# Convolution, attention and experts on one core: masked quarter products, and a Gram matrix from tokens times inverse variance

### What is the reference?

```
x = x + conv(group_norm(x))      # involution: 7x7 taps per pixel and group of 16 channels, then wp
t = tokens(x)                    # 4 x 256 tokens of 64 channels
t = t + attn(layer_norm(t))      # 2 x 8 heads; per head and sample:
                                 #   A = (e Wq)^T (e Wk), normalised over its 64 x 64 entries,
                                 #   softmax over rows, A (e Wv)^T, then Wo
t = t + ffn(layer_norm(t))       # router picks 2 of 8 experts per sample, gelu MLP, layer norm
```

### Which lines change?

It does these things:

1. Products by quarters: four matmuls of 32 rows and 64 columns in place of two of 64 rows and 128 columns. The output of a tile has 256 columns. A row still holds one foreign group beside its own; two columns of ones and zeros (part_of) pick the right one: ScalarE takes the first group times mask 0, VectorE the second times mask 1 plus the first half. The result is whole, so the projection is one matmul (wpb).
2. On ScalarE three first halves stand ahead of the first copy of a sum.
3. VectorE takes the statistics straight from PSUM. It adds eps and inverts the variance; no root is needed. ts = (t - mean) / (var + eps), the left half by VectorE and the right one by GpSimd, and gram = t^T ts. That equals e^T e up to the mean of t on one side, which is removed by centring the weights: cen = I - blk * 64 (GpSimd), wqz = cen wq and wkz = cen wkm (TensorE).
4. e itself is made later, by GpSimd from ts and the roots, and its transposes stand in the place of the warm-up matmul "softmax". CHUNKS changes with it: wqz and wkz come ahead of gram, eT behind o1.
5. The warm-up count norm1 is 2 instead of 3.

```diff
-WARM = {"start": 7, "stats": 2, "bands": 1, "norm1": 3, "gram": 1, "scores": 1,
+WARM = {"start": 7, "stats": 2, "bands": 1, "norm1": 2, "gram": 1, "scores": 1,
-    ("gram", "V"), ("eT", "A"), ("gq0", "V"), ("gq1", "A"), ("gm", "V"), ("attn0", "V"), ("attn1", "V"), ("rows", "A"), ("avar", "A"),
-    ("o0", "O"), ("o1", "O"), ("v00", "V"), ("v01", "V"), ("v10", "V"), ("v11", "V"), ("m", "V"), ("o2", "O"), ("o3", "O"),
+    ("wqz", "A"), ("wkz", "V"), ("gram", "V"), ("gq0", "V"), ("gq1", "A"), ("gm", "V"), ("attn0", "V"), ("attn1", "V"), ("rows", "A"), ("avar", "A"),
+    ("o0", "O"), ("o1", "O"), ("eT", "A"), ("v00", "V"), ("v01", "V"), ("v10", "V"), ("v11", "V"), ("m", "V"), ("o2", "O"), ("o3", "O"),
...
+            pool.tensor_scalar(cen[:, :], blk, -float(C), None, ALU.mult).then_inc(made["centring"], 1)
+            pool.wait_ge(made["centring"], 1)
+            pool.tensor_tensor(cen[:, :], cen[:, :], ident, ALU.add).then_inc(made["centring"], 1)
...
+            for i in range(NQ):
+                wait_read(pool, f"t{i}")
+                pool.wait_ge(made["e_inverse"], i + 1)
+                j = 2 * i + 1
+                pool.tensor_scalar(ts[:, j, :], t[:, j, :], norms["e"][1][:, j, 0:1], evr[:, j:j + 1], ALU.subtract, ALU.mult).then_inc(made["scaled_inputs_g"], 1)
...
+            pool.wait_ge(made["input_roots"], 1)
+            pool.tensor_tensor(e[:, :, :], ts[:, :, :], norms["e"][2][:, :].unsqueeze(2).to_broadcast([P, NT, C]), ALU.mult).then_inc(made["e"], 1)
...
+            def first_half(i):
+                wait_chunk(act, f"d{i}")
+                act.activation(dhalf[:, i, :].rearrange("p (h w) -> p h w", h=8), product_half(i, 0), ACT.Copy, scale=part_of[:, 0:1]).then_inc(made["half_products"], 1)
+            first_half(0)
+            first_half(1)
+            first_half(2)
+            read_input(0)
+            first_half(3)
...
+            def second_half(i):
+                dve.wait_ge(made["half_products"], i + 1)
+                dve.scalar_tensor_tensor(dsb[:, i, :].rearrange("p (h w) -> p h w", h=8), product_half(i, 1), part_of[:, 1:2],
+                                         dhalf[:, i, :].rearrange("p (h w) -> p h w", h=8), ALU.mult, ALU.add).then_inc(read_v, 1)
...
+                    for quad in range(P // QUAD):
+                        l, g = divmod(quad * GPAIR, G)
+                        r = slice(quad * QUAD, (quad + 1) * QUAD)
+                        ins = mm(dst[r, j * C:(j + 1) * C], xw[:, t_, q, r], wt[:, l, t_, q, :, g:g + GPAIR, :])
...
-                for g in range(GPAIR):
-                    ins = mm(bank(f"t{i}")[:, 0:P], dsb[:, g, t_, 8 * s:8 * s + 8, :], wpg[:, g, :, :], False, g == GPAIR - 1)
+                ins = mm(bank(f"t{i}")[:, 0:P], dsb[:, i, :], wpb[:, :, :], False, True)
...
+            mm(begin("wqz"), cen[:, :], wq[:, :]).then_inc(written, 1)
+            mm(begin("wkz")[:, 0:HEADS * 2], cen[:, :], wkm[:, :, :]).then_inc(written, 1)
...
-                last = mm(gram_[:, t_ * P:(t_ + 1) * P], e[:, 2 * i:2 * i + 2, :], e[:, 2 * i:2 * i + 2, :], s == 0, s == NS - 1)
-                ins = pe.transpose(eT_[:, i * P:(i + 1) * P], e[:, 2 * i:2 * i + 2, :], ident)
+                ins = mm(dst[:, t_ * P:(t_ + 1) * P], t[:, 2 * i:2 * i + 2, :], ts[:, 2 * i:2 * i + 2, :], s == 0, s == NS - 1)
...
-            keep_warm("v00", WARM["softmax"])
+            dst = begin("eT")
+            pe.wait_ge(made["e"], 1)
+            for i in range(NQ):
+                ins = pe.transpose(dst[:, i * P:(i + 1) * P], e[:, 2 * i:2 * i + 2, :], ident)
```

More of the change, by code:

```diff
@@ L173, in build @@
         wt = sb("wt", [P, 2, BH, HP, 2, G, W])
-        dsb = sb("dsb", [P, GPAIR, BH, H, W])
+        dhalf = sb("dhalf", [P, NQ, P])
+        dsb = sb("dsb", [P, NQ, P])
         t = sb("t", [P, NT, C])
+        ts = sb("ts", [P, NT, C])
+        ev = sb("ev", [P, NT])
+        evr = sb("evr", [P, NT])
+        cen = sb("cen", [P, P])
+        wqz = sb("wqz", [P, HEADS * C])
+        wkz = sb("wkz", [P, HEADS, 2])
         e = sb("e", [P, NT, C])
@@ L271, in involution_reads, with product_half @@
                          src.rearrange("p (w r q) -> p q r w", w=8, r=2)).then_inc(read, 1)
[L273 to L282, removed]
+        def product_half(i, g):
+            return bank(f"d{i}")[:, 0:2 * P].rearrange("p (h g w) -> p g h w", h=8, g=GPAIR)[:, g, :, :]
         def choice(eng, b):
@@ L462, in _ @@
             involution_reads(act, copy, [c for c, r in CHUNKS[INDEX["x0"]:INDEX["w7"] + 1] if r == "A"], read_a)
[L465 to L473, removed]
+            def first_half(i):
+                act.wait_ge(dma["const"], 16)
+                wait_chunk(act, f"d{i}")
[5 more added lines that the diff above has]
+            first_half(3)
+            read_input(1)
+            read_input(2)
+            read_input(3)
+            wait_chunk(act, "wqz")
+            copy(wqz[:, :], bank("wqz")).then_inc(read_a, 1)
             act.wait_ge(const["gram"], 1)
@@ L492, in _ @@
             act.preload_act_table(ACT.Sqrt)
+            wait_chunk(act, "eT")
+            copy(eT[:, :, :], bank("eT")).then_inc(read_a, 1)
             act.wait_ge(const["m"], 1)
@@ new lines, in input_variance, with input_inverse, input_scale @@
+            def input_variance(i):
+                dve.wait_ge(made["e_var"], i + 1)
+                dve.tensor_scalar(ev[:, 2 * i:2 * i + 2], norms["e"][1][:, 2 * i:2 * i + 2, 1], EPS, None, ALU.add).then_inc(made["input_variances"], 1)
+            def input_inverse(i):
+                dve.wait_ge(made["input_variances"], i + 1)
+                dve.reciprocal(evr[:, 2 * i:2 * i + 2], ev[:, 2 * i:2 * i + 2]).then_inc(made["e_inverse"], 1)
+            def input_scale(i):
+                j = 2 * i
+                wait_read(dve, f"t{i}")
+                dve.wait_ge(made["e_inverse"], i + 1)
+                dve.tensor_scalar(ts[:, j, :], t[:, j, :], norms["e"][1][:, j, 0:1], evr[:, j:j + 1], ALU.subtract, ALU.mult).then_inc(made["scaled_inputs"], 1)
@@ new lines, in _ @@
+            second_half(0)
+            second_half(1)
+            input_stats(0)
+            second_half(2)
+            input_moments(0)
+            input_stats(1)
+            input_variance(0)
+            second_half(3)
+            input_inverse(0)
+            input_moments(1)
+            input_stats(2)
+            input_scale(0)
+            input_variance(1)
+            input_moments(2)
+            input_inverse(1)
+            input_stats(3)
+            input_variance(2)
+            input_moments(3)
@@ L693, in _ @@
+            input_inverse(2)
+            input_variance(3)
+            input_scale(1)
+            input_inverse(3)
+            input_scale(2)
+            input_scale(3)
+            wait_chunk(dve, "wkz")
+            dve.tensor_copy(wkz[:, :, :], bank("wkz")[:, 0:HEADS * 2].rearrange("p (h l) -> p h l", l=2)).then_inc(read_v, 1)
             dve.wait_ge(const["gram"], 1)
```

86 lines of the change are left out of this document (40 added, 46 removed).

### What does the profiler show before the change?

How to read it: one execution, slowest core, us unless ns; L and a number is a source line. 1 busy time by engine, 2 the same in 40 slices (tenths; PEclk the granted TensorE clock), 3 DMA queues, 4 the chain that set the end, 5 groups by cost and what they waited for, 6 DMA issues and landing times.

```text
span 66.0 us, 1702 instructions
## 1 busy us (share of the span) xinstructions
PE 53.9 (82%) x587; PEld 37.2 (56%) x587; DVE 40.1 (61%) x177; ACT 37.2 (56%) x88; POOL 17.6 (27%) x47
## 2 busy tenths in 40 slices
PE   2998998999999498799989859999889497993310
PEld 1323464997888384289946645969334267960100
DVE  3888945979888966322439181594274483359940
ACT  0713397283459764523729931589956659615800
POOL 6997080000587000000000000000003579970000
PEclk9999999999999999999999999999999999999975
DMA  0899994980000000000000000000000000000022
GB/s 0 214 380 258 199 307 118 240 124 5 0 0 10 5 0 0 0 0 0 0 10 0 0 0 0 5 10 0 0 0 0 0 0 5 5 0 0 0 79 79
DMA packets 5528, 3.39 MB, mean 51 GB/s; under 512 B 2896, under 2 KB 5072, under 8 KB 5520
## 3 DMA queue, kind: packets, MB, share of 16 engines
q1 hardware_dynamic: 5056, 2.59, 17.2%
q10 hardware_dynamic: 288, 0.44, 1.9%
q0 software_dynamic: 176, 0.27, 1.2%
HBM read 3.03 MB, written 0.26 MB: 50 GB/s over the span
## 4 chain that ended last, share of the span: by engine, by line
PE 33%; DVE 21%; ACT 16%; issue 9%; POOL 8%; DMA 5%; POOLq 4%; DVEq 0%
PE ps L803 31%; DMA xg<-in_x 5%; ACT dsb L419 3%; ACT f L432 2%; ACT L506 2%; POOLq L286 2%; ACT e_sd L425 2%; PE ps L838 2%; DVE f_st L572 2%; ACT t L419 2%; DVE e_st L572 2%; POOL w1s L296 1%; POOL b2t L403 1%; POOL b2t L401 1%; POOLq L116 1%
## 5 line engine op out<-in xcount | busy, mean ns | idle before, releaser
L803 PE MATMUL ps<-zeros 128*128 128x512 bf16 x61 | 18.9, 422 | 2.0 <-DVE zeros L614 1.2
L803 PEld LDWEIGHTS ps<-zeros 128*128 128x128 bf16 x61 | 5.9, 106 | 7.6 <-issue 2.2
L296 POOL COPY w1s<-fw 64x128 f32 x4 | 1.1, 295 | 30.2 <-DVE pick L748 29.5
L803 PE MATMUL ps<-wt,xw 128*64 128x128 f32 x64 | 4.5, 279 | 0.1
L803 PE MATMUL ps<-w2s,h 128*128 128x64 f32 x32 | 3.8, 276 | 0.6 <-POOL w2s L394 0.6
L803 PEld LDWEIGHTS ps<-w2s,h 128*128 128x128 f32 x32 | 3.6, 192 | 1.0 <-ACT h L526 1.0
L419 ACT ACTIVATE dsb<-ps 32x256 f32<-32x256 f32 x8 | 3.0, 376 | 2.0 <-PE ps L803 1.8
L803 PEld LDWEIGHTS ps<-wt,xw 128*64 128x64 f32 x64 | 3.5, 136 | 0.7 <-issue 0.3
L526 ACT ACTIVATE h<-ps,b1s 128x256 f32<-128x256 f32 x8 | 3.1, 480 | 1.1 <-PE ps L803 1.1
L803 PE MATMUL ps<-wpg,dsb 128*128 128x128 f32 x16 | 2.8, 298 | 1.2 <-ACT dsb L419 1.1
L803 PEld LDWEIGHTS ps<-yc,taps 128*128 128x128 bf16 x128 | 3.3, 96 | 0.6 <-issue 0.6
(11 more groups left out here) (186 smaller groups left out, 126.8 us busy)
## 6 DMA issues: line engine op xcount, KB each, us to landing
fw<-in_L_ffn_W SPq DMA_DIRECT2D x3, 256.0 KB, 4.5
wvT<-in_wvT SPq DMA_DIRECT2D x1, 260.0 KB, 4.1
xg<-in_x ACTq DMA_DIRECT2D x1, 256.0 KB, 3.3
x<-in_x SPq DMA_DIRECT2D x1, 256.0 KB, 3.8
wq<-in_L_attn_Wq SPq DMA_DIRECT2D x2, 128.0 KB, 4.1
wk<-in_L_attn_Wk SPq DMA_DIRECT2D x2, 128.0 KB, 4.4
fb<-in_L_ffn_b POOLq DMA_DIRECT2D x1, 256.0 KB, 4.4
out<-res SPq DMA_DIRECT2D x2, 128.0 KB, 1.7
```

The costliest lines, as they stand in the source:

```text
L296: eng.tensor_copy(w1s[r, t_, k, :].unsqueeze(1), fw1[r, bass.ds(mine[k], 1), :]).then_inc(copied, 1)
L803: return pe.matmul(dst, lhsT, rhs, start=start, stop=stop)
```

### How fast was the old version?

| | us |
|---|---|
| median of 3 runs | 69.5 |
| lowest, highest | 69.14, 70.42 |
| the profiled execution | 68.09 |
| its span, first to last instruction | 66.0 |
| TensorE busy | 53.9 |
| VectorE busy | 40.1 |
| ScalarE busy | 37.2 |
| GpSimd busy | 17.6 |

### What was predicted before the run?

No engine was taken to bind, but a relay over ScalarE and VectorE ahead of gq. gq -3.0, transposes +0.1 and o2's bank +0.3 gave -2.6 us, from 69.5 to 66.9 us, range 66.0 to 68.5.

### What happened to the run time?

New time over old: 0.964, so faster.

| | before | after |
|---|---|---|
| median (lowest to highest, runs), timed side by side | 69.32 (68.36 to 70.42, 4) | 66.31 (66.16 to 67.78, 4) |
| ratio, 95% interval | | 0.964 [0.954, 0.974] |

A forecast was written before the change was run, and what follows sets the result against it.

The forecast's parts named there:

- The bound: Whole kernel: no engine binds but a relay; first gq matmul at 28.10 us is the mark, 3.0 earlier (bounds 2.4 to 3.3).
- Products: TensorE, each tile: 32 records 0.015 us apart, 0.48 us instead of 0.87; other bound 0.025 apart, 0.80 us, no gain.
- The stall in the first tile: TensorE, product 0: a stall of 0.32 us may stay; product ends near 17.2, or 16.8.
- Evictions and statistics: ScalarE half 0.37 us, then VectorE half 0.284; statistics read from PSUM at the price of SBUF, so the 0.28 copy goes.
- GpSimd: Its queue is the new limit: cen tensor_scalar 0.35 us, scalings 0.30 each (bounds 0.24 and 0.44), ending at 23.3 with VectorE.
- rival 2: GpSimd's scalings bind, deciding from 0.5 us each; at 0.8 us each the sum is -1.3, 68.2 us; chance 0.15.
- The mis-sized step: Start of the first gq matmul on TensorE: 25.1 us instead of 28.10, so -3.0 us.
- the forecast's own fast bound: Start of gq: -3.3 us if GpSimd is fast and only the warm-up steps between Gram products count.
- Two costs behind it: After gq: four transposes before the value products +0.1 us (0 to 0.2); o2 waiting for o0's bank +0.3 (0 to 0.4).
- The sum: Whole kernel: -3.0 + 0.1 + 0.3 = -2.6 us; 65.5 on the trace, 66.9 on the median of 69.5.
- rival 3: TensorE's clock falls from 1.0 to 0.5 by 28 us and stays, some 5 us more, 71.9; chance 0.05.
- The signs: Forecast fails if a GpSimd scaling exceeds 0.5 us, product records are 0.025 apart, or clock is under 1.0 before 60 us.

The follow-up runs named there:

- e8: Changed kernel's new products with the norm, Gram path and bank list of the kernel before; 68.50 us, ratio 1.000 to the kernel before.
- e5: Changed kernel with the three loads of the experts' weights held back until the third projected sum; 66.43 us, ratio 0.968 to the kernel before.
- e6: Changed kernel with three edits: experts' loads late, cen early and wqc behind the scalings on GpSimd, eT in avar's bank; 64.84 us, 0.946 of before.
- e2: Changed kernel with GpSimd's two cen instructions moved ahead of wkm and wqc behind the four scalings; 66.44 us, ratio 0.970 to the kernel before.
- e3: Changed kernel with the output sums' banks as before (eT in avar's bank, wkz through gm's); 66.75 us, ratio 0.966 to the kernel before.
- e4: Changed kernel without warm-up matmuls between the Gram products (norm1 0 instead of 2); 67.09 us, ratio 0.970 to the kernel before.
- e7: Changed kernel's new Gram path on the old products (64-row matmuls, quarter copies, two matmuls a projection); 68.31 us, ratio 0.998 to the kernel before.
- e1: The changed kernel run once more, unaltered, beside its variants; 67.95 us, ratio 0.972 to the kernel before.
- e9: Changed kernel with ScalarE copying the sums of tiles 0 and 1 ahead of first halves 2 and 3; 66.60 us, ratio 0.974 to the kernel before.

### Why was the prediction right, and where it was off?

The direction and the mechanism held. The gain at gq was mis-sized, and that the median is near 66.9 and in the range is in part luck.

- **The bound.** Right: a relay, not an engine. But gq came 2.17 us earlier, where the value was 3.0 and the bounds 2.4 to 3.3, so it lies outside the bounds. The relay of root and apply is gone, and in e8, which keeps it, the cheap products bring its last apply only 0.13 forward.
- **Products.** Right: (0.65 - 0.22) / 31 = 0.014 us a record, 0.015 taken. The rule of the Trainium skill (TensorE: Matmul & The Clock Gate, "Wait — 56ns, not 53.3ns?") that starts keep about 25 ns apart did not hold for these matmuls of 32 rows and 64 columns of output; by it a tile would have taken 0.80.
- **The stall in the first tile.** Off: I carried 0.32 over, it was 1.04, so the first product ended at 17.5 and not 16.8 to 17.2. It goes with the timing of an instruction packet, and not with the matmuls (e5).
- **Evictions and statistics.** Right: ScalarE's half 0.37 as said, VectorE's 0.35 for 0.28, statistics at the price of SBUF.
- **GpSimd.** The place was right, the prices were not: cen 0.53 for 0.35, a scaling 0.58 for 0.30, 0.14 above my upper bound. Its queue ended at 24.27 instead of 23.3. That is near rival 2's mechanism, which I had put to decide from 0.5 us each on. But its reason was wrong: I had the last scaling hold the last Gram product, and in the changed kernel that one starts at 24.79, 0.5 behind it. Where GpSimd's order binds, wqc holds up the scalings of the first two tiles, at a cost of 1.1 us at gq (e6 against e5). In the profiled execution it ties by luck with the stalled products (14.50 and 14.45).
- **The mis-sized step** is therefore the forecast of gq: "gq starts at 25.1 instead of 28.10: -3.0 us". It was -2.17. It rested on a first product with a third of the true stall, and on "GpSimd and VectorE finish together", worked out with half the true price of a GpSimd scaling and with nothing for the time that VectorE is held by wqc. With both limits out of the way (e6) gq is at +13.38, 3.30 earlier than before, which is the forecast's own fast bound.
- **Two costs behind it.** The four transposes cost 0 instead of 0.1: from the residual of o1 to the value products 0.78 in e2 (33.80 to 34.58) as before (35.98 to 36.76). The bank of o2 cost 0.40 for 0.3 (e3). The prediction's own range, "66.2 to 67.5", does not use both costs at their upper bounds; with them its end is 67.7.
- **What I had not seen.** From the router's matmul to the last wait of the residual sum u it is 12.50 in e2 and 12.29 before; the 0.2 lies in GpSimd's copies of the experts' weights, 1.10 instead of 0.91 from the first (w2c_g) to the product with the gates (w2s), with one more pause ahead of the last copy. Every run with the new Gram path has it, e8 does not. Its cause stays open.
- **The sum.** -2.17 + 0.40 + 0.2 = -1.6, against -2.6. The ratios 0.964 and 0.972 make it -1.9 to -2.5, so 0.3 to 0.9 is left over. The two sets themselves differ by 0.6, and nothing here explains the rest. That the median came out at 66.31, near 66.9, was luck of the starting point: 69.5 was the median of three executions all over 69.1, while the kernel's lowest times are near 68. From the profiled execution (68.09) the same sum gives 65.5, which is 0.7 to 0.9 too low.
- **The clock** (rival 3) was 1.00 from 10 to 33 us, so it did not fall by 28 us and stay low.
- **The signs.** Two of the three by which the forecast was to fail came true, though the time lies in the range: a scaling takes 0.58, over 0.5 us, and the clock row of the profiled execution shows 0.51 from 33.25 to 36.75, before 60 us. The second is not in every execution (1.00 from 10 to 60 us in e2 and e3).

### What carries over to other kernels?

Split a change and time its parts. Here each half alone is worth nothing that can be told: the old relay hides the cheap products, and the new Gram path gives 0.52 us at gq and takes about 0.6 behind it. Two late arrivals at the same point (an instruction packet, GpSimd's queue) each made the removal of the other look useless. On an engine that gets new work ahead of what others wait for, price every instruction from a row with the same kind of operands, and put what nobody waits for (wqc) behind. A difference that was worked out on a trace belongs to the execution of that trace: subtract it from its time, and not from a median of three others.

### What did the runs show of the hardware?

- **VectorE's tensor_scalar is held while GpSimd combines two SBUF inputs.** While wqc (a GpSimd tensor_tensor, 1.04 us) ran, VectorE's 128x64 scaling took 1.10 us instead of 0.30 in e4 and ended with it; a 128x2 add, 0.15 alone, took 0.73 in e7:

```profile
21.08 1.04 POOL L383 TENSOR_TENSOR wqc<-wq,wqm 128x512 f32<-128x512 f32 x1
```

```profile
21.42 0.73 DVE L721 TENSOR_SCALAR ev<-e_mv 128x2 f32<-128x2 f32 x1
```

The add ends at 22.15, wqc at 22.12. The other instructions of VectorE beside it were not held. In the changed kernel, where wqc runs from 20.91 to 21.95, a reciprocal in SBUF and the statistics from PSUM take their usual time:

```profile
21.28 0.15 DVE L724 RECIPROCAL evr<-ev 128x2 f32<-128x2 f32 x1
...
21.50 0.33 DVE L706 BATCH_NORM_STATS2 e_st<-ps 128x6 f32<-128x64 f32 x2
```

The Trainium skill (SBUF — State Buffer, "SBUF: two separate sides") says that a pair of ports is locked for a whole instruction by whichever starts first, a GpSimd operation or a VectorE one that runs in a two-port mode or has two SBUF inputs. For wqc these rows agree, with VectorE as the loser; which mode a VectorE instruction ran in no trace says. For GpSimd's scalings they do not: VectorE's scalings took 0.28 to 0.32 while one of those was running (23.31 to 23.59 within 23.09 to 23.69 in the changed kernel), and there the measurement decides.
- **Instructions travel on the DMA engines.** With a 16 KB packet that starts 1.6 us later, among weight packets, TensorE stood idle for 1.04 us in the middle of a tile, and without those loads it did not (e5). Whether the gap appears depends on how the program's start falls: e1 and e9, whose taps' run starts over 1.1 us later in the span, have none in the first tile with the same order of loads.
- **A GpSimd tensor_scalar with two pointer operands** takes 0.58 us for 128x64, and with an immediate 0.53 for 128x128, both slower than its 128x128 sum of two inputs (0.40 to 0.45) would suggest.
